# Unread multiplications on TensorE between the stages of a three-layer graph network

## The diff under test

A helper issues a given number of products of a resting tile of `same` with a resting matrix into `psS[:, 0, :]`, which nobody reads. It is called at four places: ahead of pass B, C, D and Z, each time behind waits on semaphores. The wait on `split_lo` that stood ahead of pass C moves to the place ahead of pass B.

```diff
+            def keep_busy(count, matrix):
+                for _ in range(count):
+                    pe.matmul(psS[:, 0, :], same[:, 0, :], matrix[:, 0, 0, :], start=True, stop=True)
+
...
             steps(pe, NT, U, 1, step_a, first=2, after_last=ahead_of(step_b, 1))
+            pe.wait_ge(crossed, 1 + PAIRS)
+            pe.wait_ge(same_done, ET // SG)
+            pe.wait_ge(split_lo, 1 + KC)
+            keep_busy(12, node_w[1])
             pe.wait_ge(rel_free, BLOCKS + 2)
             pe.wait_ge(graph_ready, 1)
             steps(pe, ET, U, 0, step_b)
-            pe.wait_ge(split_lo, 1 + KC)
+            pe.wait_ge(deg_added, 1 + CHUNKS)
+            pe.wait_ge(added, 16 * ET)
+            keep_busy(8, node_w[1])
             steps(pe, NT, U, 1, step_c, after_last=ahead_of(step_d, 1))
+            keep_busy(10, node_w[1])
             pe.wait_ge(rel_free, 2 * BLOCKS + 2)
             steps(pe, ET, U, 0, step_d)
...
             pe.wait_ge(sums_s, 2 * GROUPS)
             pe.wait_ge(sums_v, 3 * GROUPS)
+            pe.wait_ge(added, 16 * (2 * ET + EC))
+            keep_busy(12, node_w[0])
             steps(pe, NT, Z.unroll, 1, step_z)
```

## What the kernel has to compute

```python
def rel_conv(h, basis, comp, bias, loop_w, relu):        # twice: relu, then no relu
    hb = einsum('nd,bdo->bno', h, basis)                 # 4 bases of 512 x 512
    m = sum(comp[etypes][:, b, None] * hb[b][src] for b in range(4)) * edge_weight[:, None]
    out = segment_sum(m, dst) + bias + h @ loop_w
    return relu(out) if relu else out

h = relu(layernorm(x))
x = x + rel_conv(rel_conv(h, ..., relu=True), ..., relu=False)
h = relu(layernorm(x))
deg = segment_sum(ones, row)                             # edges and self loops
norm = rsqrt(deg)[row] * rsqrt(deg)[col]
x = x + relu(segment_sum(norm[:, None] * (h @ W.T + b)[row], col))
```

## Baseline

| what | value |
|---|---|
| median of 3 runs | 1389.09 us (1387.96 to 1394.23) |
| profiled execution | 1389.81 us, span 1388.0 us |
| TensorE (PE) busy | 1207.5 us, 87% of the span |
| VectorE, GpSimd, ScalarE busy | 972.7, 908.5, 832.8 us |
| mean granted TensorE clock | 0.945 of full speed |
| chain that ended last | PE 37%, DMA 22%, issue 15%, POOL 9%, DVE 8%, ACT 6% |

### Its profile

The page is one execution under the profiler, slowest core; times in us unless marked ns, Lnnn a source line. Parts: engine busy times, 40 slices in busy tenths (PEclk is TensorE's granted clock), DMA queues, the critical chain, the costliest instruction groups (busy, mean ns, idle before and its releaser), DMA issues.

```text
span 1388.0 us, 26024 instructions
## 1 busy us (share of the span) xinstructions
PE 1207.5 (87%) x6396; PEld 629.9 (45%) x6397; DVE 972.7 (70%) x2099; ACT 832.8 (60%) x1401; POOL 908.5 (65%) x725
## 2 busy tenths in 40 slices
PE   5999999979999849999999999997456639999997
PEld 4655555535444415555545444443122215555553
DVE  8798888876877515878876566663566627777774
ACT  3577787747666512444443455553456528888885
POOL 0076777746667553777777566664588748888886
PEclk9999999999999979999999999999576669999999
DMA  8777677677888765787878577776599966888872
GB/s 278 253 234 231 227 243 230 227 258 132 167 162 181 125 126 181 235 260 234 253 241 259 144 134 126 122 127 85 115 197 202 188 169 192 263 263 257 255 250 89
DMA packets 120986, 274.80 MB, mean 198 GB/s; under 512 B 12944, under 2 KB 12944, under 8 KB 120926
## 3 DMA queue, kind: packets, MB, share of 16 engines
q1 hardware_dynamic: 90462, 202.50, 45.7%
q0 software_dynamic: 30464, 71.58, 29.2%
HBM read 152.37 MB, written 121.66 MB: 197 GB/s over the span
## 4 chain that ended last, share of the span: by engine, by line
PE 37%; DMA 22%; issue 15%; POOL 9%; DVE 8%; ACT 6%; SPq 1%; DVEq 1%; POOLq 0%; ACTq 0%
PE psZ L1480 29%; DMA acc<-edge_ring,index 14%; PE psT L1518 4%; DMA acc<-oring 4%; POOL acc L646 4%; POOL acc L783 3%; DMA xring<-acc,edge_ring 2%; DVE edge_ring L1265 2%; ACT edge_ring L946 1%; DVE flag L1143 1%; PE psS L1468 1%; SPq L463 1%; DVE oring L1339 1%; ACT actT L838 1%; POOL combined L671 1%
## 5 line engine op out<-in xcount | busy, mean ns | idle before, releaser
L1480 PE MATMUL psZ<-node_w,actT 128*128 128x512 f16 x2880 | 663.6, 380 | 10.8 <-DVE actT L1295 5.9
L1480 PEld LDWEIGHTS psZ<-node_w,actT 128*128 128x128 f16 x2880 | 280.4, 98 | 305.9 <-DVE actT L1295 12.1
L838 ACT ACTIVATE actT<-psT 128x512 f16<-128x512 f32 x336 | 199.5, 594 | 256.0 <-PE psT L1518 233.6
L1298 DVE TENSOR_TENSOR actT<-psT,actT 128x512 f16<-128x512 f32 x256 | 176.6, 690 | 208.7 <-ACT actT L838 207.6
L1480 PE MATMUL psZ<-rel_w,actT 128*128 x1152 | 267.3, 382 | 13.8 <-issue 6.9
L646 POOL DMA_INDIRECT acc<-edge_ring,index x96 | 158.0, 1646 | 147.6 <-ACT edge_ring L946 98.7
L1480 PEld LDWEIGHTS psZ<-rel_w,actT 128*128 128x128 f16 x1152 | 111.5, 98 | 133.3 <-issue 24.9
L946 ACT ACTIVATE edge_ring<-psZ 128x512 f32<-128x512 f32 x96 | 57.3, 597 | 141.4 <-DMA acc<-edge_ring,index 65.0
L1592 PE MATMUL psZ<-combined,basis 128*128 128x512 f16 x160 | 61.5, 560 | 57.1 <-DVE combined L1391 41.1
L1295 DVE SCALAR_TENSOR_TENSOR actT<-psT,actT 128x512 f16<-128x512 f32 x80 | 54.9, 686 | 66.7 <-ACT actT L838 65.9
L747 POOL TENSOR_TENSOR gring<-gring,bias 128x1024 f32<-128x1024 f32 x40 | 95.3, 2383 | 3.9 <-issue 3.7
(11 more groups left out here) (181 smaller groups left out, 2094.7 us busy)
## 6 DMA issues: line engine op xcount, KB each, us to landing
rel_w<-acc SPq DMA_DIRECT2D x60, 516.0 KB, 4.1
acc<-zeros SPq DMA_DIRECT2D x41, 516.0 KB, 4.8
acc<-oring SPq DMA_DIRECT2D x40, 516.0 KB, 5.4
acc<-oring SPq DMA_DIRECT2D x40, 512.0 KB, 2.8
xring<-acc SPq DMA_DIRECT2D x40, 512.0 KB
xring<-in_x SPq DMA_DIRECT2D x40, 448.0 KB
gring<-in_x SPq DMA_DIRECT2D x40, 448.0 KB
gring<-acc SPq DMA_DIRECT2D x20, 516.0 KB, 5.2
```

The lines of the kernel that those rows point to most:

```text
L838: sc.activation(actT[:, k % 2, 0, :], psT[:, k % 2, :], ACT.Relu if pp is C else ACT.Copy)\
L1298: ins = v.tensor_tensor(actT[:, s, 1, :], psT[:, s, :], actT[:, s, 0, :], ALU.subtract)
L1480: last = pe.matmul(psZ[:, k % ZS, :], actT[:, s, part, c * P:(c + 1) * P], weights(half, c), start=(c == 0 and part == 0 and half == 0), s ...
```

## Timing with the edit

Change in run time: -0.57%.

| | before | after |
|---|---|---|
| median, 6 runs each | 1390.02 us (1387.96 to 1394.23) | 1382.09 us (1381.10 to 1382.78) |
| profiled execution | 1389.81 us, span 1388.0 us | 1381.49 us, span 1379.7 us |
| PE busy | 1207.5 us | 1213.4 us |
| mean granted TensorE clock | 0.945 | 0.951 |

The ratio is 0.9943 with a 95% interval of 0.9931 to 0.9955: 7.9 us faster, between 6.3 and 9.6 us.

What follows compares the result with a forecast made beforehand. First products lie on the chain that sets the end, each stage waiting for the previous one's last scatter. Gains of 1.5 + 1.8 + 1.2 + 1.0 = 5.5 us took 1389.1 to 1383.6 us, range 1380.8 to 1388.2.

Steps and rivals of the forecast that it cites:

- The mechanism: Between stages TensorE idles, its granted clock falls to the lower level (0.50, 1.2 GHz), and the next first products run slowly.
- B was forecast at 1.5 us: Ahead of the first edge pass: 1.5 us to be gained; its first twelve products took 4.45 us, against 2.75 at full clock.
- D at 1.2: Ahead of the second edge pass: 1.2 us to be gained; its first twelve products took 3.90 us, against 2.75.
- C was forecast at 1.8 us: Ahead of the second node pass: 1.8 us to be gained; its first twelve products took 4.84 us, an excess of 2.1.
- Z at 1.0: Ahead of the last node pass: 1.0 us to be gained; its first twelve products took 3.63 us, an excess of 0.9.
- the fear that the clock would come back too late: In both node passes the clock must climb from the low level during the unread multiplications, and may arrive late; no size given.
- stages paced by scatters and stores: Such stages, after an earlier start, may absorb part of the gain; no size given.
- The upper bound: Over the four stage starts the change can win back the low clock's excess and no more: about 7.3 us.
- 5.85: Excess of the first twelve products over full clock, summed over four stage starts: 1.7 + 2.1 + 1.15 + 0.9 us.
- the 1.5 us estimated for the transposes: Estimated excess in the transposes just ahead of the first products, for example 1.94 us for the eight at 516 us.
- eight multiplications ahead of C last at most 3.2 us: In the second node pass, eight at 0.40 us each start when the scatters have landed and should end before the transposes.
- The way to a slower kernel: Late multiplications push first transposes back up to 2.75 us at two node-to-edge seams, nothing gained elsewhere: about 1393 us; slower 0.06.

## Review

### Why the prediction held, and which terms were mis-sized

The kernel became 7.9 us faster (6.3 to 9.6); 5.5 us were forecast. The gain of 0.57% (0.45 to 0.69) lies just beyond the 0.5% within which the prediction had put it as most likely (chance 0.66, against 0.28 for more). The main cause is the one forecast: unread multiplications in the pauses let TensorE begin the first products of the next stage at its full clock. Where the multiplications stood, the first products of a stage took 2.75 to 2.77 us; in the kernel before they took 3.63 to 4.84 us. Profiles were taken of eight kernels: before, changed, and six with some or all of the multiplications taken out. Over these the four seams (ahead of the edge passes B and D and the node passes C and Z), each from the last work of one stage to fixed transposes at the start of the next, became shorter by 1.6 (B) + 2.5 (C) + 1.2 (D) + 1.7 (Z) = 7.0 us, which lies inside the measured interval. With the added waits alone and no multiplications the ratio to the kernel before was 1.0007 (0.9996 to 1.0019).

- The mechanism, that idle gaps between stages cost clock, was right. The four seams alone, each in a kernel of its own, gave 3.5 us (B), 2.6 us (C), 2.5 us (D) and 2.1 us (Z), all with intervals of about 1.7 to 2.1 us on either side. Their sum of 10.7 us may count D's 1.2 us three times, as the clock also stayed up at D in the profiles (one each) of the kernels with B's or C's multiplications alone; with D counted once it is 8.3 us. Intervals this wide make the sum compatible with 7.9 us and no more than that.
- B was forecast at 1.5 us and measured 1.6, D at 1.2 and measured 1.2. For D this holds only where the clock fell, which the prediction took for granted: in three of the six profiles without D's multiplications it stayed up, and the kernel with all but these was 7.6 us faster (4.9 to 10.5), so that their share in the 7.9 us is not shown.
- C was forecast at 1.8 us and measured 2.5; Z at 1.0 and 1.7. These are the terms that were mis-sized. They were kept low in the fear that the clock would come back too late after a start at the low level. In C it was back before the first products: the transposes still took 1.77 us in the profile after, the twelve products 2.75. The products make up 2.1 us of C's 2.5, which is the excess that the prediction had read off before lowering it to 1.8. The other 0.45 us lie between the last scatter and the first transposes, where TensorE waits for transfers, and more than half of them before the multiplications started, so this part is not shown to be theirs. Without it the four seams make 6.6 us, still inside the measured interval. For Z, moreover, the profile of before was a mild case: its first products took 3.63 us there, while the four other profiles without Z's multiplications had 3.65, 4.54, 4.43 and 4.21 us. The Trainium skill, "TensorE: Matmul & The Clock Gate", Part 1, says that the number of slow matmuls at a start changes from run to run in one and the same kernel. These five values, one from each of five kernels that run pass Z alike, are in keeping with that; no kernel here was profiled twice.
- It was said that stages paced by scatters and stores may absorb part of the gain. In pass B they did not: it took 195.0 us from its third transposes to its last scatter with an early start, mean of three profiles, and 196.0 us without, mean of five.
- The upper bound of "about 7.3 us and no more" for what the low clock costs stands against a measured 7.0 us for the seams, and the near agreement is partly luck, as its parts were off. Over the eight profiles the excess of the first products was 1.7 + 2.1 + 1.4 + 1.3 = 6.5 us, not 5.85. Of the 1.5 us estimated for the transposes about 0.4 us came back, ahead of Z (2.50 us from the first transposes to the first products without the multiplications, 2.07 us with them). In C the eight transposes took 1.94 us without and 1.77 to 1.97 us with them. The median's gain of 7.9 us is above the bound, but its interval holds 7.3.
- That eight multiplications ahead of C last at most 3.2 us was wrong: they took 3.57 us in all three profiles that had them. It did no harm: the first transposes started 3.61 to 3.80 us after the loads went out, against 3.69 to 4.10 us without them.
- The way to a slower kernel, multiplications that start late and push the next transposes back, did not happen. In B they ended at 307.57 us and the second transposes followed without a gap, 3.19 us after the first ones, just as before; the products behind them finished 1.5 us earlier, counted from the first transposes. (Shifts of 2.75 us at two seams would have given up to 1394.6 us, not the 1393 named.)

One thing of the two first profiles misleads: pass D was 4.4 us shorter after the change, from first to last scatter. The runs do not support that as a gain of the change. The kernel with Z's multiplications alone started D at the low clock and had 187.5 us there, inside the 185.8 to 187.9 us of those with the full clock. Whether a low-clock start costs D's scatters a little on average (189.1 us against 187.2 us, means of three and five) stays open.

### What to carry to other kernels

Where a stage must wait for the last transfer of the one before, look at the granted clock and at the first group of products behind the gap: the excess over the same group at full clock is what filler multiplications (products that nobody reads) can win. At the four seams here 6.5 us of such excess stood against 7.9 us in the end (6.3 to 9.6); the transposes just ahead of the products added little. Tie the filler to the event that starts the next loads and size it to end before they land; here 8 to 12 multiplications of 512 columns fitted. Average the excess over several profiles before sizing it, since a single one can show a mild case, and do not book a neighbouring stage's chance variation as part of the gain.

### What the runs showed of the hardware that was not expected

The clock's fall is not decided by the length of the gap alone. Ahead of pass D, without filler there, PE sat idle for 2.13 us in every one of six profiles. In three the clock fell and the first twelve products took 3.90, 4.45 and 4.04 us; in three it stayed and they took 2.76 us. The three in which it stayed are just the three kernels with filler ahead of B or C, and the three in which it fell had none at either place. With one profile of each kernel this can be an effect of the filler two hundred microseconds and more earlier, or chance (one such split in 20); no run settles it.

Nor does the fall come at once. In the kernel with the waits alone the eight transposes behind the gap, at 779.59 us, still took 0.61 us; the granted clock was 0.96 from 780.5 to 781.5 us, under the first products, and 0.50 from 781.5 to 784.5 us.

Filler across so short a gap looks like insurance here: with it the clock stayed up in both profiles that had it, and taking it out of the full set cost nothing that could be measured (7.6 us gained, 4.9 to 10.5, against 7.9).
